# Bound rows of the first unit written and read ahead of the others, with a longer run of filler matmuls directly behind the bound matmul

## The edit

The bounds used to be stored in four transfers (all heads, a quarter of the tokens each) and, when all four had landed, loaded in two. Now the first group's four heads and the first half of the tokens, which are what the first unit reads, are stored in two transfers and loaded in two with semaphores of their own. Then the other bounds are stored in four transfers; key blocks 4 and 5 are stored and the first values are loaded; and the other bounds are loaded in four transfers, ahead of the stores of key blocks 6 and 7. The second unit waits for these. The split bounds move to a place in `work` that ACT's seventh exponential overwrites, which now waits until the bounds have been stored. The filler matmuls go from 16 to 32, write another bank of PSUM, and stand ahead of the waits for the eight blocks and the bounds instead of behind them.

```diff
--- before.py
+++ after.py
@@ -108,7 +108,7 @@
 WARM_TAIL = 10
 
 
-WARM = 16
+WARM = 32
 WARM_FIRST = 7
 
 SMALL = 16 * 4
@@ -209,7 +209,7 @@
         QUARTER = TOKENS // 4
         mneg = work[:, 0:QUARTER]
         mrem = work[:, QUARTER:2 * QUARTER]
-        mparts = part_of(work[:, :].bitcast(BF16), 4 * QUARTER, 3, QUARTER)
+        mparts = part_of(work[:, :].bitcast(BF16), 26 * BANK, 3, QUARTER)
         qabs = work[:, 2 * BANK:4 * BANK]
         ABS_STAGES = (0, 2, 3, 4)
         kmags = [part_of(scratch[:, :], n * STAGE * C, STAGE, C) for n in range(2)]
@@ -303,6 +303,8 @@
         bound_parts = sem("bound_parts")
         mp_out = sem("mp_out")
         bound_in = sem("bound_in")
+        first_bound_in = sem("first_bound_in")
+        first_mp_out = sem("first_mp_out")
         q_first_in = sem("q_first_in")
         q_rest_in = sem("q_rest_in")
         k_stack_in = sem("k_stack_in")
@@ -493,16 +495,28 @@
                 sp.wait_ge(parts_out[n], 16)
             load_queries(sp, 0, 2, q_first_in)
             sp.wait_ge(bound_parts, 1)
-            for j in range(4):
-                sp.dma_start(mp[:, :, QUARTER * j:QUARTER * (j + 1)].rearrange("i h k -> h i k"),
-                             mparts[32 * j:32 * j + HEADS, :, :]).then_inc(mp_out, 16)
-            sp.wait_ge(mp_out, 64)
-            for par in range(2):
-                sp.dma_start(qst[64 * par + SHIFT:64 * par + ROWS, :, :],
-                             mp.rearrange("i (w a) k -> a i w k", a=2)[par]).then_inc(bound_in, 16)
+            def write_bounds(j, first, last, written):
+                sp.dma_start(mp[:, first:last, QUARTER * j:QUARTER * (j + 1)].rearrange("i h k -> h i k"),
+                             mparts[32 * j + first:32 * j + last, :, :]).then_inc(written, 16)
+
+            def load_bounds(w0, w1, k0, k1, loaded):
+                for par in range(2):
+                    sp.dma_start(qst[64 * par + SHIFT:64 * par + ROWS, w0:w1, k0:k1],
+                                 mp.rearrange("i (w a) k -> a i w k", a=2)[par][:, w0:w1, k0:k1]).then_inc(loaded, 16)
+
+            for j in range(2):
+                write_bounds(j, 0, GH, first_mp_out)
+            sp.wait_ge(first_mp_out, 32)
+            load_bounds(0, 2, 0, HALF, first_bound_in)
+            for j in range(2):
+                write_bounds(j, GH, HEADS, mp_out)
+                write_bounds(2 + j, 0, HEADS, mp_out)
             write_parts(4)
             write_parts(5)
             load_values(0)
+            sp.wait_ge(mp_out, 64)
+            load_bounds(0, 2, HALF, TOKENS, bound_in)
+            load_bounds(2, PAIRS, 0, TOKENS, bound_in)
             write_parts(6)
             write_parts(7)
             load_chunk(sp, 1, (4, 5))
@@ -759,6 +773,8 @@
                 bank = TAKE * ((lut0 + step) % S_SLOTS)
                 if lut0 + step >= S_SLOTS:
                     pe.wait_ge(exp_done, lut0 + step - S_SLOTS + 1)
+                if u == 1 and k == 0 and base == 0:
+                    pe.wait_ge(bound_in, 16 * 4)
                 if u == 2 and k == 0 and base == 0:
                     pe.wait_ge(q_rest_in, 16 * K_LOADS)
                     pe.wait_ge(ones_in, 16 * 4)
@@ -786,6 +802,8 @@
                 if i == 0:
                     if base == 0:
                         pe.wait_ge(rest_done, EARLY_BLOCKS + sum(step < POLY_STEP[d] for step in BLOCK_STEPS))
+                        if u == 1 and d == POLY_FIRST[u]:
+                            pe.wait_ge(bound_in, 16 * 4)
                         if u == 2 and d == POLY_FIRST[u]:
                             pe.wait_ge(q_rest_in, 16 * K_LOADS)
                             pe.wait_ge(ones_in, 16 * 4)
@@ -971,13 +989,13 @@
                                         start=True, stop=True, tile_position=(0, 32 * j))
             last.then_inc(bound_done, 1)
 
+            for i in range(WARM):
+                nc.tensor.matmul(S[:, 2, 0:P], ident[:, :], ident[:, :], start=True, stop=True)
             pe.wait_ge(rest_done, EARLY_BLOCKS)
             pe.wait_ge(bound_parts, 1)
-            for i in range(WARM):
-                nc.tensor.matmul(S[:, 5, 0:P], ident[:, :], ident[:, :], start=True, stop=True)
             pe.wait_ge(ones_in, 16 * 2)
             pe.wait_ge(q_first_in, 16 * K_LOADS)
-            pe.wait_ge(bound_in, 16 * 2)
+            pe.wait_ge(first_bound_in, 16 * 2)
             attention_pe(pe, 0)
 
             pe.wait_ge(b1_in, 16)
@@ -1049,6 +1067,8 @@
                     v = UNIT_OF_LUT[before % LUT_ALL]
                     done = SETS_FIRST[v] + (before % LUT_ALL - LUT_FIRST[v]) // 2 + 1
                     act.wait_ge(probs_used, before // LUT_ALL * SETS_ALL + done)
+                if base == 0 and a == P_SLOTS - 1:
+                    act.wait_ge(mp_out, 64)
                 act.wait_ge(scores_ready, lut0 + a + 1)
                 count = min(TAKE, BANKS - TAKE * LUT_AT[u][a - LUT_FIRST[u]])
                 s0, p0 = TAKE * ((lut0 + a) % S_SLOTS), TAKE * ((lut0 + a) % P_SLOTS)
```

## The program it belongs to

```python
def xattn(x, context, w_qkv, w_proj, b_proj):
    q, k, v = split_heads(x @ w_qkv.T)              # 16 heads of 8
    extra_k, extra_v = split_heads(context)         # 6404 rows
    k = concatenate([extra_k, k]); v = concatenate([extra_v, v])
    attn = softmax(einsum('bhnd,bhmd->bhnm', q * 8 ** -0.5, k))
    return merge_heads(einsum('bhnm,bhmd->bhnd', attn, v)) @ w_proj.T + b_proj

def ffn(x, gate_w, w1, b1, w2, b2):
    probs = softmax(x @ gate_w)
    e = argmax(probs)                               # one of eight experts for each token
    return probs[e] * (gelu(x @ w1[e] + b1[e]) @ w2[e] + b2[e])

x = x + tanh(g_xattn) * xattn(layernorm(x), ctx, ...)
return x + tanh(g_ffn) * ffn(layernorm(x), ...)
```

## Baseline

| | before |
|---|---|
| time, median of 3 runs | 910.94 us (910.13 to 912.48) |
| time of the profiled execution | 912.04 us |
| its span | 910.2 us |
| PE busy | 849.7 us (93%) |
| ACT busy | 819.9 us (90%) |
| DVE busy | 779.1 us (86%) |
| POOL (GpSimd) busy | 92.8 us (10%) |

### Profiler output for the unedited kernel

The page is one execution under the profiler, slowest core; times in us unless marked ns, Lnnn a source line. Parts: engine busy times, 40 slices in busy tenths (PEclk is TensorE's granted clock), DMA queues, the critical chain, the costliest instruction groups (busy, mean ns, idle before and its releaser), DMA issues.

```text
span 910.2 us, 16545 instructions
## 1 busy us (share of the span) xinstructions
PE 849.7 (93%) x6220; PEld 211.9 (23%) x6220; DVE 779.1 (86%) x988; ACT 819.9 (90%) x946; POOL 92.8 (10%) x126
## 2 busy tenths in 40 slices
PE   5399999999999999999999999999999999998587
PEld 4222211111111111111111111111111111124376
DVE  7559889899989998999899998999899989983355
ACT  5299999999999999999999999999999999994234
POOL 2244184000000000000000000000000000000335
PEclk9599999999999999999999999999999999999699
DMA  6564235500153000000440000000000000000830
GB/s 191 170 198 140 66 66 91 146 4 1 24 67 41 1 1 1 2 1 1 55 63 13 1 1 1 2 1 1 2 1 1 2 1 1 2 1 1 251 100 18
DMA packets 39126, 39.33 MB, mean 43 GB/s; under 512 B 5033, under 2 KB 34763, under 8 KB 38466
## 3 DMA queue, kind: packets, MB, share of 16 engines
q1 hardware_dynamic: 37890, 36.24, 17.1%
q0 software_dynamic: 864, 1.59, 0.5%
q10 hardware_dynamic: 288, 0.39, 0.1%
HBM read 27.53 MB, written 10.77 MB: 42 GB/s over the span
## 4 chain that ended last, share of the span: by engine, by line
PE 76%; ACT 12%; issue 4%; SPq 3%; DVE 2%; DMA 1%; POOL 1%; ACTq 1%; POOLq 0%; DVEq 0%
PE O L808 40%; PE S L751 25%; ACT work L1055 12%; PE O L751 4%; PE S L1021 2%; PE S L1030 1%; SPq L463 1%; PE O L855 1%; POOL slot_rows L713 1%; PE S L977 1%; PE S L867 1%; DMA k_parts<-work 0%; PE O L867 0%; ACTq L432 0%; PE O L731 0%
## 5 line engine op out<-in xcount | busy, mean ns | idle before, releaser
L1055 ACT ACTIVATE work<-S 128x1024 f32<-128x1024 f32 x844 | 776.9, 1106 | 11.3 <-PE S L751 9.8
L808 PE MATMUL O<-work,vres 128*9 128x512 f32 x3432 | 456.1, 595 | 0.0
L751 PE MATMUL S<-qst,kst 51*128 51x512 bf16 x1672 | 306.0, 385 | 13.5 <-ACT work L1055 0.5
L751 PEld LDWEIGHTS S<-qst,kst 51*128 51x128 bf16 x1672 | 73.9, 93 | 476.2 <-ACT work L1055 471.8
L1215 DVE TENSOR_SCALAR scratch<-O 128x512 int32<-128x512 f32 x138 | 95.0, 688 | 29.1 <-PE O L751 25.8
L1247 DVE SCALAR_TENSOR_TENSOR scratch<-scratch 128x1024 f32<-128x1024 f32 x92 | 112.3, 1221 | 0.0
L1242 DVE SCALAR_TENSOR_TENSOR scratch<-scratch 128x1024 f32<-128x1024 f32 x92 | 112.3, 1221 | 0.0
L1237 DVE SCALAR_TENSOR_TENSOR scratch<-scratch 128x1024 f32<-128x1024 f32 x92 | 112.1, 1219 | 0.0
L1253 DVE SCALAR_TENSOR_TENSOR scratch<-scratch 128x1024 f32<-128x1024 f32 x69 | 84.0, 1217 | 0.0
L808 PEld LDWEIGHTS O<-work,vres 128*9 128x9 f32 x3432 | 53.8, 88 | 117.8 <-issue 87.9
L696 POOL PARTITION_ALL_REDUCE lall<-lneg x1 | 0.4, 380 | 691.6 <-DVE lneg L1464 691.6
(11 more groups left out here) (189 smaller groups left out, 418.0 us busy)
## 6 DMA issues: line engine op xcount, KB each, us to landing
kst<-k_parts SPq DMA_DIRECT2D x36, 236.0 KB
k_parts<-work SPq DMA_DIRECT2D x14, 384.0 KB, 4.4
kst<-in_L_ffn_w_dram SPq DMA_DIRECT2D x16, 256.0 KB, 5.0
kst<-in_ctx_dram SPq DMA_DIRECT2D x5, 640.0 KB, 7.4
work<-in_ctx_dram SPq DMA_DIRECT2D x6, 512.0 KB, 5.7
kst<-k_parts SPq DMA_DIRECT2D x72, 32.0 KB
slot_rows<-blank SPq DMA_DIRECT2D x15, 129.0 KB, 6.6
work<-slot_rows SPq DMA_DIRECT2D x5, 387.0 KB, 6.2
```

The costliest lines, as they stand in the source:

```text
L751: return nc.tensor.matmul(S[:, bank, :] if bank < S_SLOTS * TAKE else O[:, 1, :], kst[r, 2 * (g % 2) + j // 2, t * P:(t + 1) * P], qst[r, ...
L808: return nc.tensor.matmul(O[32 * j:32 * j + D + 1, 0, :], v, p, start=start, stop=stop, tile_position=(0, 32 * j))
L1055: nc.scalar.activation(probs[:, p0:p0 + count, :], S[:, s0:s0 + count, :], ACT.Exp).then_inc(exp_done, 1)
```

## Forecast, written ahead of the run

The prediction took the opening's path to end in PE's filler, ahead of the first scores. From 910.9 us it took 4.9 for the earlier scores and added 0.9 for block 8's wait: 906.9 us, range 905.0 to 909.6.

## Measured

The edit hardly moved the run time (-0.46%).

The kernel with the change takes 907.75 us (median of 20 runs, 904.96 to 912.78) against 912.07 us before (20 runs, 909.40 to 915.84): ratio 0.9954, 95% interval 0.9942 to 0.9967, or 4.2 us less (0.0046 x 912).

What follows compares the result with a forecast made beforehand.

Steps and rivals of the forecast that it cites:

- the filler is the last wait ahead of the scores: Opening, before the change: 32 filler records run on PE from 39.38 to 45.76 us; the first scores start at 45.69.
- the bounds' loads are hidden under it: Opening, before the change: bound loads are issued by 39.33 us, land inside the filler and cost nothing.
- the scores would start near 40.8 us: First unit: filler done near 40.7 us, bounds landed near 40, so scores start 4.9 us earlier than 45.69.
- 0.9 us would be given back: Step 4: PE waits for block 8's split, its buffer held until blocks 4 and 5 land at 44.5 us; 0.9 us lost.
- the second key chunk would be issued some 1.5 us later: Opening loads: blocks 6 and 7 and the second key chunk go out some 1.5 us later, covered by the steps ahead.
- these delays might make the kernel slower: Delayed stores and six added issues hold up block 10 and the second key chunk; PE idles, clock halves: 914 us; slower 0.06.

## Looking back

### Why the prediction was right, and where its steps missed

The forecast was 4.0 us less than before (906.9 us against the 910.9 of three runs), and 4.2 us less were measured (907.75 us against 912.07). The cause is that the scores of the first unit start 5.35 us earlier, at 40.34 instead of 45.69 us, and it takes both halves of the change, the filler ahead of the waits and the first unit's bound rows ahead of the others. Before, two things held the scores beyond the split of the eighth block: 6.4 us of filler that began only when this split was done (39.38), and the bound rows, whose loads went out until 39.33. With both out of the way, the scores start 0.85 us behind the split instead of 6.37. With only the filler moved, PE idled 5.27 us for the bounds, which landed at 43.35, the clock then stood at half for the first steps, and the kernel took 0.9987 of the time before (0.9968 to 1.0006). With only the bounds ahead, the scores started at 46.18 and 45.42 us behind the filler, with ratios of 0.9979 (0.9962 to 0.9995) and 0.9987 (0.9970 to 1.0004). With both, 0.9954 (0.9942 to 0.9967), and 0.9948 in a second measurement.

Point by point:

- That the filler is the last wait ahead of the scores, and the bounds' loads are hidden under it: right, but the hiding was thin. With the filler out of the way they landed at 43.35, about 2.4 us ahead of its old end at 45.76, and that is all that moving the filler alone could win. The scores came 1.99 us earlier in that run, and ACT then idled 3.20 us among its first ten exponentials, with the clock at half to 53 us.
- That the scores would start near 40.8 us, 4.9 us earlier, with the filler over at 40.7 and the bounds in at about 40: the start was 40.34, but the filler was over at 39.12. Its clock rose 3.8 us into it, not 5.4, and the bound matmul had ended 1.1 us earlier in this execution. What came last was neither the filler nor the bounds but the split of the eighth block (39.49) and DVE's clearing of the output bank behind it (40.08), for which PE idled 1.2 us. In three profiled executions, with the filler at three lengths, the scores start 0.26 us behind that clearing; in a fourth, the changed kernel once more, the split was done at 38.09 and the filler ended last. The prediction had the split and left the clearing out. When the bounds landed, no row shows.
- That 0.9 us would be given back because block 8 must wait for block 4's buffer: this step failed. DVE took block 8 at 41.41, 0.1 us behind PE's transposes. Since DVE takes it only when block 4's store has landed, that store, issued from 38.76, had landed within 2.65 us, where the prediction had put down 5.1, the median of eight such stores. Two other things gave back. First, ACT loads a table for 1.28 us behind its last split, and a small activation follows; both used to be hidden under the filler, and now the first exponential waits for them, so that it comes 4.54 us earlier and not 5.35. In four profiled executions with the filler and the bounds both ahead it starts 2.08 or 2.09 us behind the split, whether the scores start 0.84, 0.85 or 1.28 us behind it: ACT's own work sets it there. Second, the granted clock fell to half near 44.0 us, when PE had waited for the clearing and then for ACT, and ACT idled 1.06 us among its first ten exponentials. With more filler and with small matmuls in these idle pieces of PE, the clock stayed at full speed and ACT's idle time there fell to 0.16 us. By chance the size came out near the one forecast: 5.35 less 0.81 and 1.06, with a gap of 0.23 us gone that ACT had before at 114 us, is 3.71; the 113th exponential comes 3.79 us earlier, and the span is 4.2 us shorter.
- That the second key chunk would be issued some 1.5 us later: wrong, it went out at 43.37 instead of 45.11. The chunk waits for the stores of blocks 4 and 5. These went out at 38.76 instead of 39.38, since SP now spends 0.64 us on the first unit's stores, 2.7 us waiting for them, 0.55 us on their loads and 1.51 us on the other stores, where it spent 1.76 us on all stores, 2.9 us waiting and 1.46 us on all loads. The four loads of the other bounds (1.97 us) come behind, in time in which the chunk has to wait for the stores of blocks 4 and 5 anyway. It went out 4.61 us behind them, against 5.73 before.
- That these delays might make the kernel slower, at 914 us: this did not come about; from 51.19 us on ACT runs 103 exponentials without a gap, to the end of the first unit and into the second, so no step there was held up by a late key chunk or by the second unit's bounds.

The Trainium skill, in "TensorE: Matmul & The Clock Gate", section "What's actually happening", says that "the default state is throttled, and activity releases the throttle". The trace agrees: 0.50 after PE's idle pieces, 1.00 behind the filler. In "ScalarE: Activation LUTs", section "What ACT_TABLE_LOAD costs", the Trainium skill puts the load itself at about 1283 ns; the trace has 1.28 us.

What stays open: whether and where the early bounds alone save the 0.1 to 0.2% to which their two measurements together point, when the first bounds landed in the changed kernel, and why the clock fell in the opening of one profiled execution of the changed kernel and not of another.

### What to carry to other kernels

When several waits end close together ahead of a phase, look up when each of them ends and not only the last: moving one wins no more than the distance to the next, here about 2.4 us of 5.35 (1.99 us came of it), and the next one behind those (here DVE's split and clearing, then a table load of 1.28 us on ACT) takes its share of the rest. Matmuls that only raise the clock should start when PE's own work ends, not when the other engines are done, and last until the real work comes: an idle piece behind them can undo what they were for (ACT then idled 1.06 us among its first ten exponentials here, and 3.20 us where the bounds came late).

### What the hardware showed beside that

- The clock fell although PE was not idle for long: its idle pieces were 1.2 us between filler and scores, and 0.5 to 0.8 us between the first steps. In another execution of the same kernel, with the first of these missing and the next one 0.35 us instead of 0.8, it did not fall.
- ACT's idle time among its first ten exponentials went with the clock: 1.06 us where the clock was low from 44.0 to 47.4 us, 1.30 us where it was low from 39.1 to 45.9 us (half the filler), and 3.20 us where it was low from 43.0 to 53.2 us (the filler alone moved). At full clock it was 0.16 us or none.
- Executions of one kernel differ by more than the whole effect, and the mean granted clock goes with them: the 20 runs with the change lie between 904.96 us at a mean clock of 0.983 and 912.78 us at 0.973.
- With the filler alone moved, a load of 48 KB took 4.09 us to land, with the DMA engines fully busy for part of it (share 1.05 from 41 to 42 us, 0.64 over the whole). That their load is the reason is not shown: in the same execution the last 24 KB store of the bounds took 3.82 us to land at a share of 0.27, where in the kernel before the stores took 2.9 us from their last issue at a share of 0.23.
